# Two-layer transformer on eight cores: first transfers in halves, identity products between the first dense ones, narrower logits, last sums by token tile

## The edit

- The six weight pieces and the first x are each loaded in two halves of 64 partitions, one on either queue, in the order 1, 0, 4, 5, 2, 3.
- ScalarE makes `x_full:0` before `a_hi:0`. TensorE takes `qk:3` and `qk:2` first (piece 1), then eight transposes of the identity into bank 7, then `qk:0`, `qk:1` and `v:1`, then eight more of the transposes.
- Logits: the two halves of the router's weights lie side by side, so x_hi meets both in one product of 32 columns and x_lo meets the high half in one of 16. That is four products a unit instead of six; VectorE adds the two halves in a step of its own (`router:u.8`).
- The last expert stage sums the two token tiles in two banks for its last products (`down_a`, `down_b`), with an addition and a store for each tile.
- All four order lists are new.

```diff
 ORDER = {
     "pe": """
-        fill:24 x_t:0=0 qk:1=1 qk:0=2 qk:3=3 qk:2=4 scores:0=5,6 scores:1=7,0 scores:2=1,2 scores:3=4,5 v:1=3 qk:4=6
-        v:0=0 v:3=4 qk:5=2 v:2=3 x_t:1=7 turn:1=0 scores:4=6,1 scores:5=5,2 turn:3=3 qk:7=1 turn:0=0 turn:6=7 v:5=2
...
+        fill:24.7 x_t:0=0 qk:3=1 qk:2=2 fill:8.7 qk:0=3 qk:1=4 v:1=5 fill:8.7 scores:0=6,7 scores:2=2,0 scores:1=3,5
+        scores:3=4,1 qk:5=6 v:2=2 qk:4=5 x_t:1=3 qk:6=6 v:0=0 v:3=4 v:6=7 turn:0=3 turn:3=1 turn:4=4 qk:7=0
+        scores:4=1,5 scores:5=3,6 scores:6=4,7 turn:2=2 qk:8=1 v:7=6 turn:5=0 turn:1=4 qk:9=3 turn:7=2 turn:6=4 v:5=1
...
+        av:31=6 av:30=3 out:25 out:27 out:29 out:28 out:26 out:31 out:30 cw_t:2=1 gate_up:21=5 gate_up:23=0
+        gate_up:18=2 gate_up:24=6 x_t:7=3 gate_up:20=7 down:18=4 logits:3=1 gate_up:22=2 gate_up:30=3 gate_up:28=5
+        gate_up:25=7 gate_up:34=1 gate_up:31=0 cw_t:3=2 down:19 gate_up:29=6 gate_up:26=7 gate_up:27=2 down:22
+        down:21 down:23 gate_up:33=7 gate_up:32=5 down:20 down:25 down:24 gate_up:35=3 down_b:27=2 down:26 down_b:31
+        down_a:27=6 down_a:29 down_b:30 down_a:28 down_a:30 down_b:28 down_a:31 down_b:29 down_b:33 down_a:32
+        down_a:33 down_b:32 down_a:35 down_b:34 down_a:34 down_b:35""",
...
+        x_full:0 a_hi:0 a_hi:4 a_hi:1 a_hi:5 x_hi:0 qk_hi:2 qk_hi:0 a_hi:2 take_v:1 qk_hi:1 qk_hi:3 exp:0 exp:4 exp:3
...
+        rec:20 rec:24 max:26 max:27 max:29 take_turn:21 router:0.8 router:0.0 max:28 take_turn:22 router:0.1
...
+        weigh:31 weigh:29 hidden:33 hidden:34 weigh:33 hidden:35 weigh:35 add:6 add_a:7 add_b:7""",
...
+def sum_of(name, i):
+    if name == "out":
+        return "sum", attention_stage(i // PAIRS)
+    return "sum_b" if name == "down_b" else "sum", expert_stage(i // FBLOCKS)
+ADDING = ("out", "down", "down_a", "down_b")
...
-        r_hi = sb("r_hi", [P, EXPERTS], F32R)
-        r_lo = sb("r_lo", [P, EXPERTS], F32R)
+        r_parts = sb("r_parts", [P, 2 * EXPERTS], F32R)
+        r_hi, r_lo = r_parts[:, 0:EXPERTS], r_parts[:, EXPERTS:2 * EXPERTS]
...
+            elif kind == "sum_b":
+                eng.wait_ge(added_b, COUNT["add_b", i])
+            elif kind == "sum" and ("add_a", i) in COUNT:
+                eng.wait_ge(added_a, COUNT["add_a", i])
             elif kind == "sum":
                 eng.wait_ge(added, COUNT["add", i])
             elif kind == "logits":
-                eng.wait_ge(logits_taken, COUNT["router", (i, 1)])
+                eng.wait_ge(logits_summed, COUNT["router", (i, 8)])
...
-        def load_piece(eng, j):
-            eng.dma_start(piece(raw_w, j), piece(attn_a, j)).then_inc(loaded_a[j], 16)
+        UPPER, LOWER = slice(0, DH), slice(DH, P)
+        def load_first(eng, rows):
+            eng.dma_start(x_flat[rows, 0:TILES * P], x_in[0, rows, :]).then_inc(loaded_x[0], 16)
+            for j in (1, 0, 4, 5, 2, 3):
+                cols = slice(j * 512, (j + 1) * 512)
+                eng.dma_start(raw_w[rows, cols], attn_a[rows, cols]).then_inc(loaded_a[j], 16)
...
-            eng.dma_start(x_flat[0:DH, 0:TILES * P], x_in[0, 0:DH, :]).then_inc(loaded_x[0], 16)
-            for j in (4, 5, 3):
-                load_piece(eng, j)
+            load_first(eng, UPPER)
...
-            for b in range(BATCH):
-                eng.wait_ge(added, COUNT["add", STAGES - BATCH + b])
-                eng.dma_start(out[b], x_flat[:, b * TILES * P:(b + 1) * TILES * P]).then_inc(stored, 16)
-            eng.wait_ge(stored, 16 * BATCH)
+            ends = [step for step in STEPS["dve"] if step[0] in ("add", "add_a", "add_b") and step[1] >= STAGES - BATCH]
+            for name, stage in ends:
+                b, first, count = stage % BATCH, int(name == "add_b"), TILES if name == "add" else 1
+                eng.wait_ge({"add": added, "add_a": added_a, "add_b": added_b}[name], COUNT[name, stage])
+                eng.dma_start(out[b, :, first * P:(first + count) * P],
+                              x_flat[:, (b * TILES + first) * P:(b * TILES + first + count) * P]).then_inc(stored, 16)
+            eng.wait_ge(stored, 16 * len(ends))
...
-            eng.dma_start(x_flat[DH:P, 0:TILES * P], x_in[0, DH:P, :]).then_inc(loaded_x[0], 16)
-            for j in (0, 1, 2):
-                load_piece(eng, j)
+            load_first(eng, LOWER)
...
-            def fill(count):
-
+            def fill(what):
+                count, bank = what
                 for _ in range(count):
-                    eng.transpose(banks[7][:, 0:P], ident[:, :], ident[:, :])
+                    eng.transpose(banks[bank][:, 0:P], ident[:, :], ident[:, :])
...
-            def add_to_sum(stage, step, parts, weights):
-
-
-                first, last = SUMS[stage][0] == step, SUMS[stage][-1] == step
+            def add_to_sum(step, parts, weights, tiles=range(TILES)):
+                where = sum_of(*step)
+                first, last = SUMS[where][0] == step, SUMS[where][-1] == step
                 if first:
-                    wait_bank(eng, "sum", stage)
-                for t in range(TILES):
-                    made = eng.matmul(bank_of("sum", stage)[:, t * P:(t + 1) * P], parts[:, t * P:(t + 1) * P], weights,
-                                      start=first and t == 0, stop=last, skip_group_check=True)
+                    wait_bank(eng, *where)
+                for t in tiles:
+                    made = eng.matmul(bank_of(*where)[:, t * P:(t + 1) * P], parts[:, t * P:(t + 1) * P], weights,
+                                      start=first and t == tiles[0], stop=last, skip_group_check=True)
                 return made
...
-                    tok = slice(t * P, (t + 1) * P)
-                    last = three(bank_of("logits", u)[:, t * EXPERTS:(t + 1) * EXPERTS], xt_hi[:, stage % 2, tok],
-                                 xt_lo[:, stage % 2, tok], r_hi[:, :], r_lo[:, :])
+                    tok, at = slice(t * P, (t + 1) * P), 2 * t * EXPERTS
+                    eng.matmul(bank_of("logits", u)[:, at:at + 2 * EXPERTS], xt_hi[:, stage % 2, tok], r_parts[:, :],
+                               start=True, stop=False, skip_group_check=True)
+                    last = eng.matmul(bank_of("logits", u)[:, at:at + EXPERTS], xt_lo[:, stage % 2, tok], r_hi,
+                                      start=False, stop=True, skip_group_check=True)
                 last.then_inc(logits_made, 1)
...
+            def down_a(k):
+                hidden_ready(k)
+                add_to_sum(("down_a", k), hid[:, k % HID, :], raw_e[:, 2, k % FBLOCKS, :], [0]).then_inc(down_a_made, 1)
+            def down_b(k):
+                hidden_ready(k)
+                add_to_sum(("down_b", k), hid[:, k % HID, :], raw_e[:, 2, k % FBLOCKS, :], [1]).then_inc(down_b_made, 1)
...
+            def add_a(stage):
+                eng.wait_ge(down_a_made, COUNT[SUMS["sum", stage][-1]])
+                if ("residual", stage) in COUNT:
+                    eng.wait_ge(residual_done, COUNT["residual", stage])
+                dst = batch_tiles(stage)[:, 0, :]
+                eng.tensor_tensor(dst, dst, bank_of("sum", stage)[:, 0:P], ALU.add).then_inc(added_a, 1)
+            def add_b(stage):
+                eng.wait_ge(down_b_made, COUNT[SUMS["sum_b", stage][-1]])
+                if ("residual", stage) in COUNT:
+                    eng.wait_ge(residual_done, COUNT["residual", stage])
+                dst = batch_tiles(stage)[:, 1, :]
+                eng.tensor_tensor(dst, dst, bank_of("sum_b", stage)[:, P:2 * P], ALU.add).then_inc(added_b, 1)
...
-                lg = bank_of("logits", u)[:, 0:TILES * EXPERTS].rearrange("p (t e) -> p t e", e=EXPERTS)
+                lg = bank_of("logits", u)[:, 0:2 * TILES * EXPERTS].rearrange("p (t h e) -> p t e h", h=2, e=EXPERTS)
+                if part == 8:
+                    eng.wait_ge(logits_made, COUNT["logits", u])
+                    eng.tensor_reduce(shifted, lg, AX.X, ALU.add).then_inc(logits_summed, 1)
                 if part == 0:
-                    eng.wait_ge(logits_made, COUNT["logits", u])
-                    link(eng.tensor_reduce(top[:, u % 2, 0, :], lg, AX.X, ALU.max))
+                    eng.wait_ge(logits_summed, COUNT["router", (u, 8)])
+                    link(eng.tensor_reduce(top[:, u % 2, 0, :], shifted, AX.X, ALU.max))
                 if part == 1:
                     settle()
                     if ("router_exp", u) not in SILU_TABLE:
-                        eng.tensor_tensor(shifted, lg, over_experts(u, 0), ALU.subtract).then_inc(logits_taken, 1)
+                        eng.tensor_tensor(shifted, shifted, over_experts(u, 0), ALU.subtract).then_inc(logits_taken, 1)
                     else:
-                        eng.scalar_tensor_tensor(out=shifted, in0=lg, scalar=-1.0, in1=over_experts(u, 0), op0=ALU.add,
+                        eng.scalar_tensor_tensor(out=shifted, in0=shifted, scalar=-1.0, in1=over_experts(u, 0), op0=ALU.add,
```

(92 more changed lines are left out.)

90 lines of the change are left out of this document (25 added, 65 removed).

## The program it belongs to

```python
# x (16, 256, 128) f32; 16 heads of 64; 16 experts of width 64, top 2; a shared expert of width 128
x = x + attn_a(layernorm(x))       # causal, scores / 8, softmax, w_o
x = x + ffn(layernorm(x))
x = x + attn_b(layernorm(x))       # full softmax, exact GELU, adds its own input again, Wpost
x = x + ffn(layernorm(x))          # the same weights as the first ffn

def ffn(xf):
    shared = silu(xf @ Sg) * (xf @ Su) @ Sd
    probs = softmax(xf @ Wr)                      # "logits" is xf @ Wr
    cw = top 2 of probs, else 0
    return shared + sum_e cw[:, e] * (silu(xf @ Wg[e]) * (xf @ Wu[e]) @ Wd[e])
```

## Where the time went without the edit

| | us |
| --- | --- |
| median of 3 runs | 197.04 (194.96, 197.04, 198.09) |
| the profiled execution, its own time | 195.53 |
| its slowest core (3), span in the trace | 193.7 |
| spans of cores 0 to 7 | 188.6, 193.2, 188.2, 193.7, 193.1, 188.9, 191.8, 188.4 |
| mean granted TensorE clock, cores 0 to 7 | 1.000, 0.982, 1.000, 0.981, 0.982, 1.000, 0.991, 1.000 |
| granted clock of core 3 at 8 to 9, 9 to 15, 15 to 16, 16 to 17 us | 0.94, 0.50, 0.65, 1.00 |
| core 3: TensorE busy | 184.3 (95%) |
| core 3: VectorE, ScalarE, GpSimd busy | 146.7 (76%), 132.4 (68%), 90.2 (47%) |
| core 3: TensorE not busy in 60 to 90, 90 to 120, 150 to 170, 185 to 190 us | 0.44, 0.37, 0.28, 0.25 |
| core 3: starts of the three logits products of one token tile | 62.8, 62.9, 63.0 |
| core 3: DMA in the first 12 us | 1.84 MB, mean 153 GB/s |
| core 3: first weight piece, issue to landing | 1.35 to 9.30 |

### One profiled run, no edit

How to read it: one execution, slowest core, us unless ns; L and a number is a source line. 1 busy time by engine, 2 the same in 40 slices (tenths; PEclk the granted TensorE clock), 3 DMA queues, 4 the chain that set the end, 5 groups by cost and what they waited for, 6 DMA issues and landing times.

```text
span 193.7 us, 4934 instructions; the slowest of 8 cores (188.2 to 193.7 us)
## 1 busy us (share of the span) xinstructions
PE 184.3 (95%) x1592; PEld 161.9 (84%) x1592; DVE 146.7 (76%) x512; ACT 132.4 (68%) x423; POOL 90.2 (47%) x135
## 2 busy tenths in 40 slices
PE   6389999999999999999999999999999999999994
PEld 6277789797897988899889897988699696999984
DVE  1135996779999967568889999999778998168562
ACT  3047999999997765403799786699998666633520
POOL 3010656744969563432008976752762960023041
PEclk9958999999999999999999999999999999999999
DMA  5820465733000006200052000000000000260350
GB/s 106 171 101 0 108 182 178 222 79 151 5 2 0 3 3 164 58 0 3 2 156 65 0 7 0 0 3 0 3 0 5 0 2 0 65 158 0 106 145 27
DMA packets 4039, 11.05 MB, mean 57 GB/s; under 512 B 752, under 2 KB 1328, under 8 KB 3888
## 3 DMA queue, kind: packets, MB, share of 16 engines
q1 hardware_dynamic: 3504, 9.91, 19.0%
q10 hardware_dynamic: 512, 0.85, 1.7%
HBM read 10.43 MB, written 0.33 MB: 56 GB/s over the span
## 4 chain that ended last, share of the span: by engine, by line
PE 69%; DMA 11%; issue 5%; POOL 5%; DVE 5%; ACT 2%; SPq 1%; ACTq 0%; POOLq 0%; DVEq 0%
PE bank L739 12%; PE bank L725 12%; PE bank L752 10%; PE bank L713 10%; PE bank L644 7%; PE bank L646 6%; PE bank L645 6%; DMA cw_wide<-cw_kept 5%; DMA raw_w<-in_attn_a 4%; PE bank L690 3%; POOL probs L504 2%; POOL raw_e L407 2%; DMA cw_kept<-cw_rows 2%; DVE raw_e L992 1%; PE bank L666 1%
## 5 line engine op out<-in xcount | busy, mean ns | idle before, releaser
L504 POOL TENSOR_TENSOR probs<-probs,rec 128x512 f32<-128x512 f32 x32 | 33.1, 1053 | 30.4 <-DVE rec L905 30.1
L509 POOL TENSOR_TENSOR probs<-probs,rec 128x128 f32<-128x128 f32 x64 | 32.9, 544 | 24.1 <-DVE rec L905 24.1
L912 DVE COPY probs_t<-bank 128x384 f32<-128x384 f32 (+1 forms) x64 | 38.1, 613 | 4.1 <-PE bank L725 4.1
L584 ACT ACTIVATE probs<-bank,negmax 128x256 f32<-128x256 f32 x64 | 29.7, 488 | 6.1 <-DVE negmax L890 5.9
L725 PE MATMUL bank<-ident,probs 128*128 128x128 f32 x224 | 31.7, 276 | 0.3 <-POOL probs L504 0.3
L584 ACT ACTIVATE probs<-probs,negmax 128x128 f32<-128x128 f32 x64 | 28.3, 449 | 1.5 <-DVE negmax L898 1.4
L725 PEld LDWEIGHTS bank<-ident,probs 128*128 128x128 f32 x224 | 24.9, 141 | 3.7 <-issue 1.9
L739 PE MATMUL bank<-probs_t,values 128*64 128x256 f32 (+1 forms) x256 | 26.4, 356 | 0.0
L739 PEld LDWEIGHTS bank<-probs_t,values 128*64 128x64 f32 x256 | 16.7, 137 | 8.1 <-issue 0.8
L890 DVE TENSOR_REDUCE negmax<-bank 128x2 f32<-128x512 f32 x32 | 21.1, 681 | 2.4 <-PE bank L713 2.3
L898 DVE CUSTOM_DVE_ANT_0 probs<-bank,masks 128x128 f32<-128x128 f32 x64 | 19.4, 349 | 4.2 <-issue 2.1
(11 more groups left out here) (104 smaller groups left out, 427.7 us busy)
## 6 DMA issues: line engine op xcount, KB each, us to landing
cw_wide<-cw_kept SPq DMA_DIRECT2D x16, 256.0 KB, 4.6
raw_w<-in_attn_b SPq DMA_DIRECT2D x3, 512.0 KB, 4.3
raw_e<-in_experts SPq DMA_DIRECT2D x1, 1152.0 KB, 5.6
raw_w<-in_attn_a SPq DMA_DIRECT2D x3, 256.0 KB, 8.1
raw_w<-in_attn_a ACTq DMA_DIRECT2D x3, 256.0 KB, 8.5
raw_e<-in_experts SPq DMA_DIRECT2D x1, 576.0 KB, 3.7
raw_o<-in_attn_a SPq DMA_DIRECT2D x1, 512.0 KB, 4.8
raw_o<-in_attn_b SPq DMA_DIRECT2D x1, 512.0 KB, 4.7
```

Of the source, the lines that this page charges most:

```text
L504: last = eng.tensor_tensor(probs[:, h % PROBS, :, :], probs[:, h % PROBS, :, :], rec[:, h % PROBS, :].unsqueeze(2).to_broadcast([P, TILES, ...
L509: last = eng.tensor_tensor(part, part, rec[:, h % PROBS, t:t + 1].to_broadcast([P, (t + 1) * P]), ALU.mult)
L584: last = eng.activation(probs[:, h % PROBS, t, 0:keys], scored, ACT.Exp, scale=-1.0 if causal else 1.0, bias=negmax[:, h % PROBS, t:t + 1] ...
L912: eng.tensor_copy(probs_t[:, h % TURNS, 0:cols], bank_of("turn", h)[:, 0:cols]).then_inc(turn_taken, 1)
```

## On the chip

New time over old: 1.0132, so slower.

| | before | after |
| --- | --- | --- |
| median | 197.34 us (194.96 to 198.43, 6 runs) | 198.03 us (196.71 to 199.22, 6 runs) |
| ratio after to before | | 1.0132, 95% interval 1.008 to 1.0185 |
| profiled execution, own time | 195.53 | 196.71 |
| spans of its cores | 188.2 to 193.7 | 192.1 to 194.9 |
| mean granted clock of its cores | 0.981 to 1.000 | 1.000 on all |

The account below looks back on a forecast made before the run. TensorE, busy 95% of the span, was the bound. Slowest core 193.7 - 5.5 + 2.3 - 0.8 - 0.3 = 189.4 us, plus 1.8 us beyond the span and 1.1 us for late cores: 192.3 us, 8 in 10 between 189.8 and 195.8 us.

Parts of the forecast that it names:

- The start: Wait for the first weight piece: gap shrinks to about 1 us, clock should hold, slow cores reach 188.2 us, 5.5 us less.
- The identity products: Sixteen added on TensorE at 0.14 us each: +2.3 us, some of it under waits for later pieces.
- The new orders: Order lists: can win at most the 1.3 us that TensorE idles in the table's stretches; counted as nothing.
- The logits: Router logits on TensorE: two of six small products a unit fewer, 0.1 us each, -0.8 us over four units.
- The end: Last addition of 0.42 us and the store are halved: about -0.3 us.
- The rival that was named: Start: halves land late, clock falls, identity products take 4.6 us at half clock: 200.5 us; slower by over 2%: 0.08.

## Review

### Why the prediction was wrong

**The main cause.** The change lets all eight cores start alike and at full clock, which is worth 5 us on the late ones. But it also makes every core's path 5.5 us longer, and so the slowest core ends later than before. In eleven executions of the kernel before, the cores at full clock (0.999 or 1.000) ended at 187.9 to 190.6 us (median 188.65 us, 28 of 88 cores). In the six with the change they ended at 192.1 to 197.1 us (median 194.2 us, 41 of 48 cores). The prediction had that path only 1.2 us longer: 2.3 us for the identity products, less 0.8 us for the logits and 0.3 us for the end. Between the earliest core of before (188.2 us) and the slowest after (194.9 us) the 6.7 us divide like this: 3.4 us up to the transposes of x for the stage before the last, 1.1 us from those to the transposes of the last stage, 2.2 us from there to the end. Of the 3.4 us, the sixteen identity products are 2.06 us. The 1.1 us go with the steps that the new orders moved around the third router. Of the 2.2 us, 1.67 us are waits for experts that are not yet weighed by the router.

**The start: right.** The prediction said that the wait for the first weight piece would shrink to about 1 us, the clock would hold, and late cores would come up to the early ones. The first product now starts at 7.1 to 7.8 us on all cores instead of up to 10.3 us, and the profiled cores all have a mean clock of 1.000. In four of the other five executions one to three cores still show 0.990 or 0.991. Two things were changed at once, the transfers in halves and the whole x made ahead of the first rounding; no run tells what each of them gave.

**The identity products: right in size, wrong in what they are for.** They were put at 2.3 us, some of it under waits. Added alone to the kernel before, they set an early core back by 2.06 us. But without them, and with the transfers in halves, the kernel took 211.8 us with the old orders and 214.3 us with the new, since groups of cores fell to a clock of 0.81 from about 12 us on, for over 130 us. The prediction knew only the clock of an idle TensorE and had no term for one lost in full work. It happened in all eleven executions without them, on 72 of 88 cores; with them and the halves it happened in 2 of 17. What triggers it was not isolated. The kernel before, without identity products and with whole pieces, had it in only two of eleven executions, on two cores each. Its cores start their plain fp32 products less closely together (7.4 to 10.3 us in its profiled execution, 7.1 to 9.2 us in those without identity products and with halves), which would fit a load that rises on all cores together. No run shows that to be the reason.

**The new orders: counted as nothing, they have a cost.** This is the first step that failed. The argument was that they could win at most the 1.3 us that TensorE idled, and it left out that they could add waits. The router's exponential was moved between two GELUs, which takes two more table loads of 1.28 us on ScalarE, and an expert product that waits for ScalarE was put into the middle of VectorE's router, which held it for 3.7 us (161.70 to 165.40 us). The transposes of the expert weights went behind eight output products that wait for the GELUs. With these three put back together, and the rest of the change kept, the leg between the last two stages' transposes fell from 18.1 us to 16.95 us on every core, the 16.97 us of before; the share of each was not measured. The Trainium skill's page "ScalarE: Activation LUTs", under "What ACT_TABLE_LOAD costs", puts a load at 1283 ns and a switch with its drain at 2.66 us. The trace agrees with the 1.28 us, and shows no drain at it: the activation ahead ends at 160.13 us, the load starts at 160.15 us, and the next activation starts at 161.44 us when the load is over. Other waits of the new orders (1.0 us in all for the scaled probabilities) stay with those steps put back. The new orders also win something: with the old orders and all else changed the kernel took 199.05 us and was no faster, and TensorE waited 1.8 to 5.7 us for weighed experts instead of 0.4 to 2.1 us.

**The logits: wrong in sign.** The saving of two products a unit was put at 0.8 us in all. TensorE does save them, 0.2 us in the second unit. But the sum of the halves is one more VectorE step in a chain that TensorE waits for at its end. With the old orders, the narrow logits brought waits of 0.5 to 0.6 us for the router. Net they cost 0.2 us in the second unit and 0.1 us in the third (16.97 to 17.10 us for its leg).

**The end: its gain was missed and its loss not seen.** The halved additions and stores were to give 0.3 us. From the start of the last stage's addition to the end of the span it is 2.6 us before (185.64 to 188.2 us) and 2.8 us after (192.10 to 194.9 us). Both tiles' sums end together with TensorE's last products, so the first addition of 0.29 us begins only 0.23 us ahead of the second. What does weigh is the round trip ahead of it, in which the router's weights are stored to DRAM and loaded again, spread over the partitions. The prediction had it in no term. The last store took 1.42 to 1.46 us on all cores before and 2.17 to 2.57 us after. The four loads behind it took 4.2 to 4.8 us before (each core's median) and 4.7 to 5.9 us after. In all, TensorE waited 0.4 to 2.1 us for weighed experts instead of at most 0.7 us. The Trainium skill's page "DMA: Bandwidth & Descriptors", under "Latency and other measured facts", gives HBM access as 0.2 us on average and 2 us at high load, and calls it the larger part of a transfer's fixed cost. It would fit cores that reach their round trips together: counted from each core's own start, the last stores are issued within 2.3 us of each other after, and spread over 5.6 us before. No run shows it to be the cause. With the identity products alone added to the kernel before, TensorE waited 1.4 to 4.6 us for weighed experts, and the earliest core, whose third store came 1.7 us ahead of any other's, had a slow store (2.81 us) as well. The stores of the first two units took 1.42 to 1.50 us in every kernel, but for a single one of 3.5 us. Why late stores are slow stays open.

**The 1.3 us that are left of the way to the last stage but one.** The earliest core after reached that stage's transposes at 151.52 us, just the 2.06 us behind the earliest core of before (149.46 us). The core that ended last came there at 152.84 us. It had lost 0.8 us against the earliest in its first 19 us, 0.46 us of them in a wait for the rounded rest of x (`xt_lo`). It lost 0.6 us more between the transposes of the third and the fourth of the eight stages, 0.45 us of them in a wait for weighed experts.

**The rival that was named** (the halves land late, the clock falls, 200.5 us) didn't happen with the change. With the identity products alone in the kernel before, late cores did pay for both: they ended at up to 200.9 us, and the execution took 202.96 us.

### What to carry to other kernels

Where cores differ by their start, repair of the start gives at most the distance to the early cores; price whatever it adds on the early cores, since they set the result from then on. An order list is no neutral part of a change: for each engine look at what a step waits for and what stands behind it, above all at functions of different tables on ScalarE and at a short serial chain such as a router, into which no step should go that waits for another engine. Look also for a transfer that stands in the chain, such as the router's weights through DRAM here: a wait that is hidden before the change may not stay so. And don't take products that look like padding out before a run has shown the granted clock without them.

### What the runs showed of the hardware

- A clock of 0.81 that comes in full work and stays: with the transfers in halves, the old orders and no identity products, a core had 1.00 to 11 us, 0.85 to 12 us and 0.81 from then to 150 us at least, and ended at 209 us, where the cores at full clock ended at 193 to 196 us. It took cores two by two (0 and 1, 2 and 3, 4 and 5, 6 and 7), not always a whole die. Sixteen identity products of 0.13 us between and behind the plain products kept all six executions of the change free of it; three of the other four kernels that had them still met it, on two or four cores, in one execution each.
- A store of 16 KB to DRAM took 1.41 to 1.50 us or up to 2.95 us. With one exception (3.53 us at 67 us) all the slow ones were issued after 162 us of the span.
- Two products fewer and one VectorE step of 0.21 us more made a unit 0.1 to 0.2 us longer, net.
